# Routing weights of 13 of 16 expert units per step: from TensorE selector products to DMA broadcasts from a DRAM copy

## The chip, the cores and the metric

The kernel runs on one core of one Trainium2 chip. The metric is the device time of the whole program in microseconds (us), the median of several executions. Before the change it is 681.45 us, the median of 3 runs (679.61 to 683.44).

## The reference

x is 8 sequences of 1024 rows of 128 numbers, fp32. From c come six modulation rows per sequence (shift, scale, gate, twice). The block is

```
h = layernorm(x) * (1 + ca) + sa
x = x + ga * attn(h)          # layernorm, Q/K = elu+1, causal linear attention,
                              # output product, layernorm, feed-forward with gelu (128 -> 512 -> 128)
h = layernorm(x) * (1 + cb) + sb
x = x + gb * ffn(h)
```

and ffn is a mixture of 16 small experts (128 -> 64 -> 128) with a shared one:

```
scores = sigmoid(xf @ gate_w.T);  the two best of 4 groups, then the best 4 of their experts
comb[t, e] = scores[t, e] if expert e was chosen for row t, else 0
h = silu(w1[e] xf) * (w3[e] xf)
y = sum over e, i of  h[t, e, i] * w2[e, :, i] * comb[t, e]
z = shared expert, same form, no weight
```

Every row goes through all 16 experts; the routing weight comb multiplies each expert's hidden values, and is 0 for 12 of them.

## The kernel before, in words

The 8 x 1024 rows are cut into 8 steps. A step takes 512 rows (4 tiles of 128) from each of two sequences, q = 0 and q = 1; the linear attention's state is carried from a step to the next. An iteration of the outer loop works on four steps at once: c (the experts of a finished step), s (attention and feed-forward), p (Q, K, V) and m (loads and the first layer norm). There are nine: the first has no c, the last has c alone. The order of the work is written out by hand: each engine has its own stream of instructions, and in each the iteration is a loop over slots n = 0 to 19 in which the parts of c, s, p and m are placed. Semaphores tie the streams together.

Experts are taken two at a time: two experts of 64 hidden values fill 128 partitions, and that is a unit. A step has 8 units and the shared expert for q = 0 (slots 0 to 8), and the same for q = 1 (slots 9 to 17). The values lie transposed, 128 hidden values on partitions by 512 rows. One unit goes like this:

- c_up (L501 on): TensorE makes w1 x into PSUM bank A and w3 x into bank B, three fp32r products each (high and low parts), the helper lines L329, L330, L331. w1 waits until silu of the unit before has read bank A (silu_done), w3 until c_gu of the unit before has read bank B (gu_ready).
- c_silu (L768): ScalarE, g = silu(bank A), 128x512, into one of two buffers.
- c_comb (L519 to L529): TensorE spreads the routing weights of the unit's two experts over 64 partitions each, by one product of a constant 0/1 matrix sel[:, unit, :] with combT, into PSUM bank C. combT is the step's weights transposed, 32 rows (the fp32r part and the rest of each weight) by 2 x 512. It waits until c_hidden of the unit before has read bank C.
- c_gu (L1176): VectorE, gu = bank B x g.
- c_hidden (L1185): VectorE, hid = bank C x gu, one of three buffers.
- c_down (L540): TensorE adds w2 hid to bank Y, for the unit two slots earlier.

Around slot 6 (MLP_SLOT) TensorE runs the feed-forward of step s (L458 to L467), ScalarE its gelus with two table loads, VectorE the statistics and h of step m, and GpSimd six elementwise operations on 128x512 (two more of them per step stand elsewhere). Slots 13 to 17 of VectorE carry the routing of step s in 13 small dependent links (a_route), in between the expert products. The last link gives `parts`, TensorE transposes it in slot 18 (a_parts, L490) into PSUM bank R, and ScalarE copies both halves into combT (L759). SP issues all DMAs in its own order: loads of x, stores of the output, and a copy of X to Xo. The memory for y2 (feed-forward output) is in use between slots 6 and 7 only.

Of the kernel before, what the change touches and what calls it, by code (L numbers as in the profile page):

```python
# [27 lines left out]
P = 128  # L28
# [16 lines left out]
MLP_SLOT = 6  # L45
GF = 4
# [4 lines left out]
def layer_kernel(nc, a):  # L51
# [4 lines left out]
    with ExitStack() as ctx:  # L56
# [13 lines left out]
        sel = sb("sel", [P, UNITS, P], F32R)  # L70
# [57 lines left out]
        combT = sb("combT", [P, 2, W], F32R)  # L128
# [17 lines left out]
        comb = sb("comb", [P, 8, E])  # L146
# [6 lines left out]
        o = sb("o", [P, 2, TILES, D])  # L153
        eqk = [u1[:, q, :, :].rearrange("p t d -> p (t d)") for q in range(2)]
# [39 lines left out]
        cT_in, s_sel = sem("cT_in"), sem("sel_ready")  # L194
        xa_in = [sem("xa_in0"), sem("xa_in1")]
# [45 lines left out]

        def shared_bank(c, q):

            return psR[:, q, :] if c == LAST else psC[:, :]
# [9 lines left out]
        raw_sel = y2[:, :, :].rearrange("p q t -> p (q t)")  # L254
# [26 lines left out]
        def _(sp):  # L281
# [10 lines left out]

            get([(cT[:, :], "cT")], cT_in)
# [32 lines left out]
        def _(pe):  # L326
# [84 lines left out]
            def a_sums(s, t):  # L411
                nums, kv = nums_of(s, t), kv_of(s, t)
                if t == 0:
                    pe.wait_ge(v_ready, 2 * s + 2)
                    pe.wait_ge(state_ready, s + 1)
                    if not (isinstance(s, int) and s == 0):
                        pe.wait_ge(tanh_done, s)
                        pe.wait_ge(combT_ready, s)
                elif s:
# [74 lines left out]
            def c_up(c, n, s):  # L494
# [18 lines left out]
                if not first:  # L513
                    pe.wait_ge(gu_ready, 2 * UNITS * c + UNITS * q + uu)
# [4 lines left out]
            def c_comb(c, n):  # L519
                q, uu = unit(c, n)  # L520
                if uu == UNITS:
# [3 lines left out]
                if c == LAST and n == ALLU + 1:  # L525
                    pe.wait_ge(hid_ready, 2 * ALLU * c + UNITS)
                elif n:
                    pe.wait_ge(hid_ready, 2 * ALLU * c + n)
                pe.matmul(psC[:, :], sel[:, uu, :], combT[:, q, :], start=True, stop=True).then_inc(comb_ps, 1)  # L529
# [126 lines left out]
        def _(act):  # L656
# [77 lines left out]
            def a_y2(s, q):  # L734
                act.wait_ge(f2_ps, 2 * FC * s + FC * q + FC)
                if s == 0:
                    act.wait_ge(s_weights, 3)
                b = seq(s, q)
# [209 lines left out]
        def _(dve):  # L948
# [160 lines left out]
            def a_route(s, link):  # L1109
# [47 lines left out]
                elif link == 11:  # L1157
                    for dst in (comb[:, :, :], parts[:, :, 0:E].bitcast(F32R)):
                        last = dve.scalar_tensor_tensor(out=dst, in0=marked[:, :, 0:E], scalar=CHOSEN / 2,
                                                        in1=score[:, :, :], op0=ALU.is_ge, op1=ALU.mult)  # L1160
                else:
                    dve.tensor_tensor(parts[:, :, E:2 * E], comb[:, :, :], parts[:, :, 0:E],
                                      ALU.subtract).then_inc(parts_ready, 1)
                    return
                last.then_inc(route, 1)


            def c_gu(c, n):
# [5 lines left out]
                i = 2 * UNITS * c + UNITS * q + uu + 1  # L1174
                dve.wait_ge(w3_ps, i)
                dve.tensor_tensor(gu[:, n % 2, :], psB[:, :], g[:, n % 2, :], ALU.mult).then_inc(gu_ready, 1)  # L1176

            def c_hidden(c, n):
# [3 lines left out]
                i = 2 * UNITS * c + UNITS * q + uu + 1  # L1182
                dve.wait_ge(gu_ready, i)
                dve.wait_ge(comb_ps, i)
# [103 lines left out]
            def iteration(c, s, p, m):  # L1288
                for n in range(2 * ALLU + 2):
# [146 lines left out]
```

## Time and profile before

| | |
|---|---|
| median of 3 runs | 681.45 us (679.61 to 683.44) |
| the profiled execution, device time | 683.17 us |
| its span, first to last instruction | 681.4 us |
| mean granted TensorE clock | 0.958 |
| instructions | 8796 |
| TensorE matmul, weight load | 644.9, 424.4 us busy |
| VectorE, ScalarE, GpSimd | 518.4, 299.7, 159.9 us busy |
| moved by DMA | 20.89 MB, mean 31 GB/s |

The profile is one execution. The engine times are sums of instruction times; a matmul's end is modelled and overlaps its follower, so TensorE's busy time and the mean of a product say less than the distance between starts. The chain of work that ended last is followed back from the last instruction through whatever released each step. What a line waited for stands in brackets behind its row as the idle time before it and the releaser.

### The profile page before, as it was taken

The page shows a single profiled execution, that of the slowest core. Times are in us where ns is not written, and L with a number is a line of the kernel's source. Part 1 is how long each engine was busy: PE and PEld are TensorE (multiplying, and loading weights), DVE is VectorE, ACT ScalarE, POOL GpSimd, SP SyncE. Part 2 cuts the span into 40 slices and gives each one's busy share as a digit, 9 for nine tenths or more (in the row PEclk, how much of TensorE's full clock was granted, in tenths as well). Part 3 has the DMA queues.
Part 4 walks back from the last instruction along what each step waited for, and adds up shares of the span by engine and source line. Part 5 has one row for each costly group of instructions (what it writes and reads, how often), then busy time and mean ns, then how long its engine had stood idle before and what let it go on. Part 6 is the DMA issues. An engine that isn't in the chain of part 4 may idle for free.

```text
span 681.4 us, 8796 instructions
## 1 busy us (share of the span) xinstructions
PE 644.9 (95%) x2808; PEld 424.4 (62%) x2808; DVE 518.4 (76%) x1644; ACT 299.7 (44%) x508; POOL 159.9 (23%) x202
## 2 busy tenths in 40 slices
PE   6668799999999999999999999999989997999997
PEld 4444566666666766666666767666656665667664
DVE  7889867988778877988779887988764877267554
ACT  4605635543465345543464344543455433442321
POOL 2445221521143021520143021520150203110000
PEclk9759779999999999999999999999989999899999
DMA  7210300000300030000300030000200011000100
GB/s 240 62 31 1 94 1 0 1 8 9 109 0 1 15 108 2 0 3 15 109 1 0 17 100 10 1 0 16 78 0 0 16 42 37 1 0 16 46 6 27
DMA packets 29647, 20.89 MB, mean 31 GB/s; under 512 B 2144, under 2 KB 27680, under 8 KB 29600
## 3 DMA queue, kind: packets, MB, share of 16 engines
q1 hardware_dynamic: 29600, 20.33, 9.6%
q8 instruction: 22, 0.36, 0.2%
q14 instruction: 25, 0.20, 0.1%
HBM read 11.93 MB, written 4.19 MB: 24 GB/s over the span
## 4 chain that ended last, share of the span: by engine, by line
PE 79%; DVE 10%; ACT 5%; issue 2%; POOL 1%; ACTq 0%; DVEq 0%; POOLq 0%
PE psCY L540 17%; PE psAB L329 11%; PE psAB L331 9%; PE psAB L330 9%; PE psR L467 7%; PE psCY L529 5%; PE psR L429 3%; PE psR L434 2%; PE psR L483 2%; PE psP L408 2%; PE psR L425 2%; PE psR L358 2%; DVE un L969 1%; PE psR L490 1%; PE psP L372 1%
## 5 line engine op out<-in xcount | busy, mean ns | idle before, releaser
L768 ACT ACTIVATE g<-psAB 128x512 f32<-128x512 f32 x128 | 76.4, 597 | 172.7 <-PE psAB L331 171.6
L540 PE MATMUL psCY<-hid,w 128*128 128x512 f32 (+1 forms) x288 | 148.9, 605 | 0.1
L1176 DVE TENSOR_TENSOR gu<-psAB,g 128x512 f32<-128x512 f32 x128 | 87.9, 687 | 71.3 <-ACT g L768 39.8
L329 PE MATMUL psAB<-h_h,w_h 128*128 128x512 f32 x256 | 131.3, 513 | 0.0
L331 PE MATMUL psAB<-h_l,w_h 128*128 128x512 f32 x256 | 102.1, 399 | 0.0
L330 PE MATMUL psAB<-h_h,w_l 128*128 128x512 f32 x256 | 101.7, 397 | 0.0
L1185 DVE TENSOR_TENSOR hid<-psCY,gu 128x512 f32<-128x512 f32 x128 | 88.0, 687 | 10.1 <-PE psCY L529 8.0
L329 PEld LDWEIGHTS psAB<-h_h,w_h 128*128 128x128 f32 x256 | 48.8, 190 | 31.6 <-issue 19.5
L467 PE MATMUL psR<-gf,f 128*128 128x512 f32 x128 | 64.0, 591 | 0.0
L731 ACT ACTIVATE gf<-psAB,f1bias 128x512 f32<-128x512 f32 x64 | 43.1, 686 | 42.6 <-PE psAB L331 30.7
L330 PEld LDWEIGHTS psAB<-h_h,w_l 128*128 128x128 f32 x256 | 49.0, 191 | 20.3 <-issue 14.1
L540 PEld LDWEIGHTS psCY<-hid,w 128*128 128x128 f32 (+1 forms) x288 | 51.4, 190 | 16.1 <-issue 8.6
L529 PE MATMUL psCY<-combT,sel 128*128 128x512 f32 x128 | 56.0, 437 | 0.8 <-ACT combT L759 0.4
L331 PEld LDWEIGHTS psAB<-h_l,w_h 128*128 128x128 f32 x256 | 48.7, 190 | 11.5
L889 POOL TENSOR_TENSOR h_l<-h2T,h_h 128x512 fp32r<-128x512 f32 x16 | 20.6, 1286 | 125.0 <-ACT h_h L750 125.0
L1002 DVE SCALAR_TENSOR_TENSOR h<-u,rstd_x,modr 128x128 f32<-128x128 f32 x64 | 37.2, 644 | 5.7 <-issue 5.6
L329 PE MATMUL psAB<-u2T_h,f_h 128*128 128x512 f32 x48 | 35.8, 747 | 2.7 <-ACT gf L731 2.1
L529 PEld LDWEIGHTS psCY<-combT,sel 128*128 128x128 f32 x128 | 24.3, 190 | 18.2 <-ACT combT L759 6.1
L859 POOL TENSOR_TENSOR ve_x<-mv_x,eps 128x8 f32<-128x8 f32 x16 | 3.4, 210 | 136.9 <-DVE mv_x L963 136.9
L358 PE MATMUL psR<-ident,un 128*128 128x128 f32 x128 | 19.0, 295 | 14.4 <-DVE un L969 14.1
L467 PEld LDWEIGHTS psR<-gf,f 128*128 128x128 f32 x128 | 24.0, 188 | 8.6 <-issue 3.6
L664 ACT ACTIVATE u<-h,shift_h,rstd_h 128x128 f32<-128x128 f32 x52 | 21.4, 485 | 16.8 <-POOL shift_h L865 16.8
(227 smaller groups left out, 1101.2 us busy)
## 6 DMA issues: line engine op xcount, KB each, us to landing
xa<-in_x SPq DMA_DIRECT2D x16, 256.0 KB, 4.1
xb<-in_x SPq DMA_DIRECT2D x16, 256.0 KB, 4.4
Xo<-X SPq DMA_DIRECT2D x8, 512.0 KB, 3.2
out<-o SPq DMA_DIRECT2D x16, 256.0 KB, 2.3
X<-in_w1T SPq DMA_DIRECT2D x1, 512.0 KB, 4.7
Xo<-in_w3T SPq DMA_DIRECT2D x1, 512.0 KB, 5.5
w<-in_w2T SPq DMA_DIRECT2D x1, 512.0 KB, 6.3
y<-in_sel SPq DMA_DIRECT2D x1, 512.0 KB, 5.3
```

The costliest lines, as they stand in the source:

```text
L329: pe.matmul(out, w_h, x_h, start=start, stop=False)
L330: pe.matmul(out, w_l, x_h, start=False, stop=False)
L331: return pe.matmul(out, w_h, x_l, start=False, stop=stop)
L358: last = pe.transpose(bank[:, t * P:(t + 1) * P], src[:, t, :], ident[:, :])
L467: pe.matmul(psR[:, q, :], f2[:, j, :], gf[:, i % GF, :], start=(j == 0), stop=(j == FC - 1)).then_inc(f2_ps, 1)
L529: pe.matmul(psC[:, :], sel[:, uu, :], combT[:, q, :], start=True, stop=True).then_inc(comb_ps, 1)
L540: pe.matmul(psY[:, :], w2[rows, uu, :], hid[rows, n % 3, :], start=(n % ALLU == 0), stop=(n % ALLU == ALLU - 1)).then_inc(w2_ps, 1)
L731: act.activation(gf[:, i % GF, :], (psA, psB)[i % 2][:, :], ACT.Gelu, bias=f1bias[:, i % FC:i % FC + 1]).then_inc(gelu_done, 1)
L768: act.activation(g[:, n % 2, :], psA[:, :], ACT.Silu).then_inc(silu_done, 1)
L1002: last = dve.scalar_tensor_tensor(out=h[:, q, t, :], in0=u[:, q, t, :], scalar=rstd["x"][:, k:k + 1], in1=modr[:, ROW_SA, seq(m, q), :], o ...
L1176: dve.tensor_tensor(gu[:, n % 2, :], psB[:, :], g[:, n % 2, :], ALU.mult).then_inc(gu_ready, 1)
L1185: dve.tensor_tensor(hid[:, n % 3, :], psC[:, :], gu[:, n % 2, :], ALU.mult).then_inc(hid_ready, 1)
```

## The change

Three units of q = 0 (slots 0 to 2) keep the selector product. For the other 13 (SPREAD) the weights reach all partitions by DMA. The routing's last links put the full weights into columns 32 to 47 of `parts`; the transposes bring them to partitions 32 to 47 of bank R; ScalarE copies q = 0 and VectorE q = 1 into combF, a view of 16 partitions of y2. SP writes combF to a tensor comb_rows in DRAM, waits for it, and then fetches for each unit two rows, each broadcast over 64 partitions, into a ring of 8 buffers (cbuf). The two VectorE products of such a unit change places: first gc = g x cbuf (into gu), then hid = bank B x gc. So bank B is read last, and the next w3 waits for hid_ready instead of gu_ready. The order of everything else stays. The first feed-forward product of bank B waits for hid_ready as well.

```
+NSEL = 3
+SPREAD = 2 * UNITS - NSEL
+RING = 8
-        sel = sb("sel", [P, UNITS, P], F32R)
+        sel = sb("sel", [P, NSEL, P], F32R)
-        combT = sb("combT", [P, 2, W], F32R)
+        combT = sb("combT", [P, W], F32R)
+        cbuf = sb("cbuf", [P, RING, W])
-        comb = sb("comb", [P, 8, E])
+        combF = y2[2 * E:3 * E, :, :]
...
 SP
+            def spread(c, first, last):
+                for i in range(first, last):
+                    q, uu = SPREAD_UNITS[i]
+                    r = i % RING
+                    if i >= RING:
+                        sp.wait_ge(gc_ready, SPREAD * c + i - RING + 1)
+                    for k in range(2):
+                        sp.dma_start(cbuf[F * k:F * k + F, r, :],
+                                     a["comb_rows"][2 * uu + k, q, :].partition_broadcast(F)).then_inc(cbuf_in[r], 16)
+            def comb_out(c):
+                for q in range(2):
+                    sp.wait_ge(combF_ready[q], c + 1)
+                if c:
+                    sp.wait_ge(gc_ready, SPREAD * c)
+                sp.dma_start(a["comb_rows"], combF).then_inc(combD_in, 16)
+                sp.wait_ge(combD_in, 16 * c + 16)
+                spread(c, 0, 2)
...
                 if c is not None:
-                    for q in range(2):
-                        sp.wait_ge(out_ready, 2 * c + q + 1)
-                        sp.dma_start(rows_of(out_v, q, c), o[:, q, :, :]).then_inc(stored[q], 16)
+                    spread(c, 2, SPREAD)
+                    sp.wait_ge(out_ready, 2 * c + 1)
+                    sp.dma_start(rows_of(out_v, 0, c), o[:, 0, :, :]).then_inc(stored[0], 16)
+                    if s is not None:
+                        comb_out(s)
+                    sp.wait_ge(out_ready, 2 * c + 2)
+                    sp.dma_start(rows_of(out_v, 1, c), o[:, 1, :, :]).then_inc(stored[1], 16)
                 if s is not None:
                     sp.wait_ge(X_ready, 2 * s + 2)
                     sp.dma_start(Xo[:, :, :, :], X[:, :, :, :]).then_inc(Xo_ready, 16)
+                    if c is None:
+                        comb_out(s)
...
 TensorE
                     if c is not None and j == 1:
-                        pe.wait_ge(gu_ready, 2 * UNITS * c + MLP_SLOT)
+                        pe.wait_ge(hid_ready, 2 * ALLU * c + MLP_SLOT)
...
-                if not first:
-                    pe.wait_ge(gu_ready, 2 * UNITS * c + UNITS * q + uu)
+                if not first and q == 0 and 1 <= uu <= NSEL:
+                    pe.wait_ge(gu_ready, NSEL * c + uu)
+                elif not first:
+                    pe.wait_ge(hid_ready, 2 * ALLU * c + n - (uu == 0) - (uu == 0 and n == ALLU + 1))
...
             def c_comb(c, n):
-                q, uu = unit(c, n)
-                if uu == UNITS:
+                if n >= NSEL:
                     return
...
-                pe.matmul(psC[:, :], sel[:, uu, :], combT[:, q, :], start=True, stop=True).then_inc(comb_ps, 1)
+                pe.matmul(psC[:, :], sel[:, n, :], combT[:, :], start=True, stop=True).then_inc(comb_ps, 1)
...
 ScalarE
-                act.activation(combT[:, :, :], psR[:, :, :], ACT.Copy).then_inc(combT_ready, 1)
+                act.activation(combT[:, :], psR[:, 0, :], ACT.Copy).then_inc(combT_ready, 1)
+                act.activation(combF[:, 0, :], psR[2 * E:3 * E, 0, :], ACT.Copy).then_inc(combF_ready[0], 1)
...
 VectorE
+            def a_combF(s):
+                dve.wait_ge(parts_ps, s + 1)
+                dve.tensor_copy(combF[:, 1, :], psR[2 * E:3 * E, 1, :]).then_inc(combF_ready[1], 1)
...
                 (c_gu)
+                if n >= NSEL:
+                    i = spread_index(q, uu)
+                    dve.wait_ge(cbuf_in[i % RING], 2 * 16 * ring_fills(c, i % RING, i))
+                    dve.tensor_tensor(gu[:, n % 2, :], g[:, n % 2, :], cbuf[:, i % RING, :], ALU.mult).then_inc(gc_ready, 1)
+                    return
...
                 (c_hidden)
+                if n >= NSEL:
+                    dve.wait_ge(gc_ready, SPREAD * c + spread_index(q, uu) + 1)
+                    dve.wait_ge(w3_ps, 2 * UNITS * c + UNITS * q + uu + 1)
+                    dve.tensor_tensor(hid[:, n % 3, :], psB[:, :], gu[:, n % 2, :], ALU.mult).then_inc(hid_ready, 1)
+                    return
...
                     if s is not None and n == 18:
                         c_gu(s, 0)
+                        a_combF(s)
```

## Rows read from the trace of the kernel before

**Rows 1.** The page: busy us by engine; the chain that ended last.

```profile
PE 644.9 (95%) x2808; PEld 424.4 (62%) x2808; DVE 518.4 (76%) x1644; ACT 299.7 (44%) x508; POOL 159.9 (23%) x202
...
PE 79%; DVE 10%; ACT 5%; issue 2%; POOL 1%; ACTq 0%; DVEq 0%; POOLq 0%
```

**Rows 2.** Groups by form: busy us, mean ns | idle before; last row from the timeline.

```profile
L529 PE MATMUL psCY<-combT,sel 128*128 128x512 f32 x128 | 56.0, 437 | 0.8 <-ACT combT L759 0.4 <-DVE hid L1172 0.2
...
L759 ACT ACTIVATE combT<-psR 128x1024 fp32r<-128x1024 f32 x8 | 8.2, 1024 | 18.1 <-PE psR L490 18.1
...
41.58 0.67 DVE L1284 TENSOR_TENSOR f_l<-g,f_h 128x512 fp32r<-128x512 f32 x1
```

**Rows 3.** Windows: busy us of PE, PEld, DVE, ACT, POOL; clock, DMA share, GB/s.

```profile
321.70:398.50 76.80, 76.63 (x347) 50.67 (x346) 61.87 (x201) 36.44 (x62) 19.06 (x24) 1.00 0.09 28
398.50:477.00 78.50, 78.31 (x358) 51.49 (x357) 66.47 (x210) 37.13 (x63) 20.45 (x27) 1.00 0.09 28
632.30:681.40 49.10, 44.54 (x160) 28.47 (x160) 24.91 (x36) 12.74 (x21) 1.28 (x1) 0.97 0.08 27
```

**Rows 4.** Chain in order of time, one unit in slot 16: start us, us, what.

```profile
388.25 0.86 PE psCY L540 x2
...
390.51 0.23 PE psCY L529
390.74 0.86 PE psCY L540 x2
```

**Rows 5.** Timeline of one unit, slot 15: start us, us, engine, instruction [idle before <-releaser].

```profile
310.34 0.40 PE L329 MATMUL psAB<-h_h,w_h 128*128 128x512 f32 x1
...
310.54 0.60 ACT L768 ACTIVATE g<-psAB 128x512 f32<-128x512 f32 x1 [1.89 <-PE psAB L331]
...
311.31 0.69 DVE L1176 TENSOR_TENSOR gu<-psAB,g 128x512 f32<-128x512 f32 x1 [0.48 <-PE psAB L331]
...
312.04 0.69 DVE L1185 TENSOR_TENSOR hid<-psCY,gu 128x512 f32<-128x512 f32 x1
```

**Rows 6.** Timeline, unit 6's gu and TensorE's next w3, step that gates rows.

```profile
439.16 0.68 DVE L1176 TENSOR_TENSOR gu<-psAB,g 128x512 f32<-128x512 f32 x1
...
440.24 0.40 PE L330 MATMUL psAB<-h_h,w_l 128*128 128x512 f32 x1
```

**Rows 7.** Timeline: first gelus and TensorE behind them; hidden 9 and its follower.

```profile
348.83 1.27 ACT L731 ACTIVATE gf<-psAB,f1bias 128x512 f32<-128x512 f32 x2
...
349.57 0.51 PE L329 MATMUL psAB<-u2T_h,f_h 128*128 128x512 f32 x1
...
370.86 0.66 DVE L1185 TENSOR_TENSOR hid<-psCY,gu 128x512 f32<-128x512 f32 x1
...
371.57 0.51 PE L529 MATMUL psCY<-combT,sel 128*128 128x512 f32 x1
```

**Rows 8.** Timeline of VectorE and GpSimd in the feed-forward slot.

```profile
356.57 5.30 DVE L1002 SCALAR_TENSOR_TENSOR h<-u,rstd_x,modr 128x128 f32<-128x128 f32 x4 [2.82 <-issue]
361.80 0.68 DVE L1176 TENSOR_TENSOR gu<-psAB,g 128x512 f32<-128x512 f32 x1
...
360.46 1.27 POOL L885 TENSOR_TENSOR xg<-xg,xb 128x512 f32<-128x512 f32 x1
```

**Rows 9.** Timeline and window: two idle times of TensorE, the clock after one.

```profile
61.92 0.50 PE L329 MATMUL psAB<-u2T_h,f_h 128*128 128x512 f32 x1 [1.63 <-ACT gf L731]
62.26 0.40 PE L330 MATMUL psAB<-u2T_h,f_l 128*128 128x512 f32 x1
...
501.67 1.97 PE L358 MATMUL psR<-ident,un 128*128 128x128 f32 x8 [2.40 <-DVE un L969]
...
502.00:504.50 2.50, 2.50 (x11) 1.98 (x9) 1.86 (x4) 0.65 (x1) 2.03 (x2) 0.50 0.00 0
```

**Rows 10.** DMA: issue on SP's queue (start, us); issues by tensor (KB, us to landing).

```profile
12.53 0.44 SPq L291 DMA_DIRECT2D y<-in_sel  x1
...
ob_row<-in_o_b SPq DMA_DIRECT2D x1, 64.0 KB, 2.9
```

More of the change, by code:

```diff
@@ L194, in layer_kernel @@
         cT_in, s_sel = sem("cT_in"), sem("sel_ready")
+        combF_ready = [sem("combF_ready0"), sem("combF_ready1")]
+        combD_in, gc_ready = sem("combD_in"), sem("gc_ready")
+        cbuf_in = [sem(f"cbuf_in{r}") for r in range(RING)]
         xa_in = [sem("xa_in0"), sem("xa_in1")]
@@ L240, in unit, with spread_index, ring_fills @@
             return n // ALLU, n % ALLU
+        SPREAD_UNITS = [(0, uu) for uu in range(NSEL, UNITS)] + [(1, uu) for uu in range(UNITS)]
+        def spread_index(q, uu):
+            return UNITS * q + uu - NSEL
+        def ring_fills(c, r, i):
+            return c * len(range(r, SPREAD, RING)) + i // RING + 1
         def shared_bank(c, q):
@@ L253, in layer_kernel @@
         raw_sh = hid
-        raw_sel = y2[:, :, :].rearrange("p q t -> p (q t)")
+        raw_sel = y2[:, 0, 0:NSEL * P]
         raw_qk = wqk
@@ L418, in a_sums @@
                         pe.wait_ge(combT_ready, s)
+                        pe.wait_ge(combF_ready[0], s)
+                        pe.wait_ge(combF_ready[1], s)
                 elif s:
@@ L524, in c_comb @@
                     pe.wait_ge(combT_ready, c + 1)
-                if c == LAST and n == ALLU + 1:
-                    pe.wait_ge(hid_ready, 2 * ALLU * c + UNITS)
-                elif n:
+                else:
                     pe.wait_ge(hid_ready, 2 * ALLU * c + n)
-                pe.matmul(psC[:, :], sel[:, uu, :], combT[:, q, :], start=True, stop=True).then_inc(comb_ps, 1)
+                pe.matmul(psC[:, :], sel[:, n, :], combT[:, :], start=True, stop=True).then_inc(comb_ps, 1)
             def c_down(c, n, s):
@@ L737, in a_y2 @@
                     act.wait_ge(s_weights, 3)
+                elif q == 0:
+                    act.wait_ge(combD_in, 16 * s)
                 b = seq(s, q)
@@ L1157, in a_route @@
                 elif link == 11:
-                    for dst in (comb[:, :, :], parts[:, :, 0:E].bitcast(F32R)):
+                    for dst in (parts[:, :, 2 * E:3 * E], parts[:, :, 0:E].bitcast(F32R)):
                         last = dve.scalar_tensor_tensor(out=dst, in0=marked[:, :, 0:E], scalar=CHOSEN / 2,
@@ L1161, in a_route @@
                 else:
-                    dve.tensor_tensor(parts[:, :, E:2 * E], comb[:, :, :], parts[:, :, 0:E],
+                    dve.tensor_tensor(parts[:, :, E:2 * E], parts[:, :, 2 * E:3 * E], parts[:, :, 0:E],
                                       ALU.subtract).then_inc(parts_ready, 1)
@@ L1173, in c_gu @@
                     return
-                i = 2 * UNITS * c + UNITS * q + uu + 1
-                dve.wait_ge(w3_ps, i)
+                if n >= NSEL:
[3 more added lines that the diff above has]
+                    return
+                dve.wait_ge(w3_ps, 2 * UNITS * c + uu + 1)
                 dve.tensor_tensor(gu[:, n % 2, :], psB[:, :], g[:, n % 2, :], ALU.mult).then_inc(gu_ready, 1)
@@ L1181, in c_hidden @@
                     return
-                i = 2 * UNITS * c + UNITS * q + uu + 1
-                dve.wait_ge(gu_ready, i)
-                dve.wait_ge(comb_ps, i)
+                if n >= NSEL:
[3 more added lines that the diff above has]
+                    return
+                dve.wait_ge(gu_ready, NSEL * c + uu + 1)
+                dve.wait_ge(comb_ps, NSEL * c + uu + 1)
                 dve.tensor_tensor(hid[:, n % 3, :], psC[:, :], gu[:, n % 2, :], ALU.mult).then_inc(hid_ready, 1)
@@ L1406 @@
     row = np.arange(P)[:, None, None]
-    spread = (row % E == 2 * np.arange(UNITS)[:, None] + index // F) & (row < 2 * E)
+    spread = (row % E == 2 * np.arange(NSEL)[:, None] + index // F) & (row < 2 * E)
     arrays = {
@@ L1432 @@
     a["out"] = nc.dram_tensor("out", arrays["x"].shape, F32, kind="ExternalOutput").ap()
+    a["comb_rows"] = nc.dram_tensor("comb_rows", (E, 2, W), F32, kind="Internal").ap()
     layer_kernel(nc, a)
```

## The prediction

> **What bounds the kernel now.** I read the page first. TensorE is busy 95% of the span (granted clock 0.958), VectorE 76%, and the chain that ended last is 79% TensorE [rows 1]. So removing TensorE work should pay, if nothing stands right behind it. The 128 selector products have a mean of 437 ns in the list of groups [rows 2], but their ends are modelled and overlap; the chain in order of time gives their real price. In a saturated stretch one unit runs from one down product to the next, 388.25 to 390.74, 2.49 us: 0.86 for the down product (two records), 0.23 for the selector product, and the other 1.40 is six expert products of 0.23 [rows 4]. A selector product costs 0.23 us, not 0.44.
>
> Second, the stretches of single steps. A loaded step (321.7 to 398.5) has TensorE 76.6 of 76.8 us and VectorE 61.9; one that also gates modulation rows has VectorE 66.5 of 78.5; the last one, which only finishes units, 24.9 of 49.1 [rows 3]. VectorE at 80 to 85% in a loaded step, in strict order, is the thing to watch. Third, the timeline of one unit and the places where VectorE is already late.
>
> **The change, part by part.** Times are against the profiled execution, 683.17 us (span 681.4); the median of the runs shown is 681.45, 1.7 less.
>
> *Removed:* 13 of 16 selector products in each of 8 steps, 104 x 0.235 (0.23 and its spacing) = 24.4 us of TensorE. This is the upper end.
>
> *The latency that replaces it.* Before, bank B is free for the next w3 product when `gu` (L1176) has read it; afterwards only when the last product, the new `hidden`, has. And `hidden` needs `gc` = g x weights, which needs silu. Count from E, the end of w1 of a unit, which is the start of its w3. Silu starts at 310.54 when w3 starts at 310.34 (+0.20) and takes 0.60; a VectorE product takes 0.69 and its dependent follows 0.04 later (311.31, 312.04) [rows 5]; TensorE's next product starts 0.17 us after a release (gu at 439.16 ends 439.84; the second of three products at 440.24, less 0.23, is 440.01) [rows 6]. So the next w3 can't start before E + 0.20 + 0.60 + 0.03 + 0.69 + 0.04 + 0.69 + 0.17 = E + 2.42, plus any routing link A between the two VectorE products (0 to 0.21). TensorE itself is ready at E + 0.70 + 0.86 + 0.70 = E + 2.26. The stall moves w3 but not w1 of that unit, so two units take 2.42 + A + 2.26: 2.34 to 2.45 us a unit against 2.49 before and 2.26 unhindered. In a steady run a removed product is worth 0.04 to 0.15, not 0.235.
>
> *gc itself:* both inputs in SBUF. The nearest row is L1284, the same shape from SBUF, 0.67 us, against 0.69 with PSUM [rows 2, 5]. I take 0.69; VectorE's work is otherwise unchanged.
>
> *Slot by slot through a loaded step.* Units 3 and 4: other TensorE work lies between, `hidden` is early; 2 x 0.235 = 0.47 gained. Unit 5: TensorE afterwards waits for ScalarE's first gelus (start 348.83, 0.69 each, so 349.52; TensorE goes on at 349.57) [rows 7]; that chain starts at silu 5 and holds nothing removed. `hidden` 5 now comes behind the two splits and delays the second feed-forward bank about half a us, which this same wait covers. Net 0. Unit 6: VectorE is held by its h products until 361.80 [rows 8]; `hidden` 6 then ends at 363.22, w3 of unit 7 starts at 363.39 and not 363.04, 0.35 late, of which the missing selector product of unit 7 gives 0.235 back: 0.1 lost. In the three steps that gate rows gu 6 already is what w3 waited for [rows 6]; one more product behind it is 0.73 and 0.235 comes back: 0.5 lost. Units 9 to 11: `hidden` 9 ends at 371.52 and the selector product of unit 10 at 371.57 already waited for it [rows 7]; now w3 of unit 10 waits, 0.7 us of work behind instead of 0.23; it comes back before the transposes, which wait for the third normalisation. Net 0. Unit 12: silu 11 is late behind ScalarE's normalisation; estimate 0.1 lost. Units 13 to 16 by the loop above, links included: 0.4 gained. The combT copy is 512 columns instead of 1024, 1.02 us each before [rows 2], about 0.6 for half; but a second copy of the 16 rows stands behind it: 0.15 gained for the selector product, nothing for the one after. VectorE's copy of the other half (about 0.69, before the h statistics) delays ScalarE's u1 by 0.6 and is covered by about half a us of slack in front of w1 of unit 2, which has no removed product before it.
>
> Sum: -0.47 + 0.1 + 0.1 - 0.4 - 0.15, about -0.8 in the two plain steps (1.6), -0.4 in the three that gate rows (1.2).
>
> *The two steps without a new x block* (c = 5, 6) wait for VectorE at unit 5 already: TensorE idle 2.40 us at 501.67 while GpSimd works, and the clock then falls to 0.50 for 2.5 us [rows 9]. There `gc` 5 stands under GpSimd's multiplications; price about 0.65 plus 0.25 for the later bank; gained elsewhere about 1.4 since VectorE is light later. 0.5 each, 1.0.
>
> *Last step:* no links, VectorE half idle: 11 units x 0.15, and two at full value: 2.1.
>
> Total 1.6 + 1.2 + 1.0 + 2.1 = 5.9: 683.2 becomes 677.3, and the median 681.45 becomes **675.5 us**. The bounds are 24.4 gained, and, from below, the costs in rivals two and three.
>
> *DMAs.* Per step one write of 64 KB and 26 broadcasts of 128 KB. SP spends 0.44 us on each issue and the next comes 0.48 after the last; the broadcast of one row over partitions (ob_row, 64 KB) landed in 2.9 us [rows 10]. With the copies done at T: write landed about T + 2.9, the four for units 3 and 4 issued by T + 4.8, landed by T + 7.7; unit 3 needs them some 12.5 us after T (in the timeline of that step copies would end about 321.8, gu 3 starts at 334.3): 5 us of cover. The twelve that fill the ring go behind the output store, the X copy, a wait for the store and the loads of x, from about T + 9.5, and end near T + 18; unit 5 needs the first at T + 22. Later ones run eight units ahead. What stands behind SP's wait for `gc` is the first output store, needed a step later. In the last step the cover is about 1 us only. Cost taken: 0; if each were 2 us slower, the last step would lose 1 to 2.
>
> *GpSimd and two SBUF inputs.* Row: h products (two SBUF inputs, four operations) took 5.30 us under GpSimd's multiplications, 1.3 for each 128 columns, where 512 columns take 0.69 without GpSimd [rows 5, 8], while gu, with PSUM as one input, never shows this. The Trainium skill, "SBUF — State Buffer", section "Who interferes with whom", says that a VectorE instruction with two SBUF inputs and a GpSimd instruction that reads SBUF exclude each other; by that rule, and the trace agrees, `gc` is exposed where `gu` was not. By my timeline it meets GpSimd once in each of the two c = 5, 6 steps; in the others GpSimd's last multiplication ends at 361.73, just before `gc` 6 [rows 8].
>
> **Rivals.**
> 1. *TensorE stays the only bound*: 24.4 us, 657. For it: 95% busy. Against: the 2.42 loop and the waits at units 6, 9 and 12. 8%.
> 2. *No change*: the places where VectorE and ScalarE are late set every loaded step, and only the last one gains, 2 us: 679.5. 20%.
> 3. *Slower: GpSimd's operations hold `gc`.* Eight GpSimd operations of 1.3 us a step are 10.4 of 77 us, 14%. If arrivals fall anywhere and not where I put them, 13 `gc` meet about 2 of them, 0.65 to 1.3 us each, and now w3 waits directly for the result. The point from which it decides is unit 6: if `gc` 6 meets the last gating multiplication, it waits 1.3 us on the path, in every one of 7 steps, and with the second meeting 2 us: 14 - 6 = 8 slower, 689. For it: rows 8. Against: the h products in front of gc 6 end when GpSimd ends. A related worse end: a TensorE wait above 2.4 us brings the half clock [rows 9], some 2 us more each; after 1.63 us it did not fall (61.92, the next product 0.34 later) [rows 9]. 20%.
>
> **How the numbers follow.** Forecast 52%, rivals 8, 20 and 20. The forecast's own range is 669 to 679. About 0.5% (3.4 us) is what this measurement tells from no change: faster than 678.0 is nearly all of the forecast (48) and rival 1: 0.56; within: rival 2 and the rest: 0.22; slower: 0.22. The range reaches into both: 663 to 689.
>
> **What would show it.** L529 x24; the unit in a steady run at 2.34 to 2.45 and w3 (the second L329) with idle released by VectorE's hidden; in the last step the same near 2.34. Units 3 and 4 each 0.235 shorter. At unit 7 and 10 a wait of w3. gc at 0.69, and longer only at unit 5 of c = 5, 6. No VectorE wait on a DMA. Wrong if the steady unit is 2.26 (rival 1), if gc has a mean above 0.8 (rival 3), or if VectorE waits on cbuf.

## The result

The kernel after takes 674.49 us (median; 668.8 to 677.84), the kernel before beside it 682.32. The ratio is 0.9881, with a 95% interval of 0.9848 to 0.9915: 1.2% faster. Against 681.45, the median shown before, 675.5 was forecast. The profiled execution took 672.56 us, of which the span is 670.8, against 683.17 and 681.4 before.

The page of the kernel after: busy time by engine, the shares of the chain that ended last by engine, groups of instructions (busy us, mean ns | idle before them, and what ended it), and DMA issues (KB, us to landing).

```profile
PE 622.8 (93%) x2704; PEld 402.4 (60%) x2704; DVE 521.6 (78%) x1652; ACT 300.0 (45%) x516; POOL 162.7 (24%) x202
...
PE 70%; DVE 18%; issue 4%; ACT 3%; POOL 2%; DVEq 0%; ACTq 0%; POOLq 0%
...
L373 PE MATMUL psAB<-h_h,w_h 128*128 128x512 f32 x256 | 134.8, 526 | 11.9 <-DVE hid L1242 11.1
L1230 DVE TENSOR_TENSOR gu<-g,cbuf 128x512 f32<-128x512 f32 x104 | 73.2, 704 | 59.8 <-ACT g L816 59.6
...
L373 PEld LDWEIGHTS psAB<-h_h,w_h 128*128 128x128 f32 x256 | 48.8, 191 | 55.2 <-DVE hid L1242 26.0
L1242 DVE TENSOR_TENSOR hid<-psAB,gu 128x512 f32<-128x512 f32 x104 | 71.7, 689 | 5.7 <-PE psAB L375 3.6
...
cbuf<-comb_rows SPq DMA_DIRECT2D x208, 128.0 KB, 3.0
```

TensorE has 104 products less (x2808 to x2704; [rows 1] before) and 22.1 us less busy time; the span lost only 10.6. VectorE's share of the chain went from 10% to 18%. The other two rows to look at are L373's: the first matmul of a w3 product now stands behind `hid` for 11.1 us, its weight load for 26.0. The product of two SBUF inputs, `gu<-g,cbuf` (gc, L1230), has a mean of 704 ns. VectorE never waits for the broadcasts, 3.0 us to landing each (the median).

Now step by step, from the first selector product of a step to that of the next (columns as in [rows 3]).

```profile
87.47:165.31 77.84, 75.45 (x332) 48.66 (x330) 65.44 (x207) 36.57 (x63) 19.65 (x24) 0.97 0.21 62
165.31:240.91 75.60, 73.94 (x335) 47.78 (x334) 62.34 (x202) 36.50 (x64) 19.36 (x24) 1.00 0.25 75
240.91:318.54 77.63, 75.43 (x334) 49.13 (x334) 65.66 (x206) 36.61 (x64) 19.66 (x24) 0.98 0.24 73
318.54:394.17 75.63, 73.97 (x334) 47.79 (x333) 62.35 (x202) 36.51 (x64) 19.38 (x24) 1.00 0.24 74
394.17:470.36 76.19, 73.96 (x334) 47.81 (x333) 65.61 (x206) 36.51 (x64) 19.67 (x24) 1.00 0.24 74
470.36:547.46 77.10, 74.02 (x334) 47.74 (x333) 53.87 (x164) 36.50 (x64) 17.39 (x20) 1.00 0.22 66
547.46:623.86 76.40, 70.91 (x294) 45.55 (x293) 48.00 (x145) 28.10 (x48) 12.74 (x14) 0.96 0.21 67
623.86:670.80 46.94, 42.08 (x148) 25.29 (x147) 24.85 (x36) 12.99 (x22) 1.28 (x1) 0.97 0.32 103
```

The rows are steps c = 0 to 7. The plain step c = 3 is 75.63 and was 76.80 [rows 3]; the last is 46.94 and was 49.06, its start taken at the selector product. The gating step c = 4 is 76.19 and was 77.03. c = 2, of the same work, is 77.63: its clock is 0.98, and we come back to it. c = 5 and 6 together went from 156.81 to 153.50, and all of that in c = 5 (80.48 to 77.10; 76.33 to 76.40 in c = 6). c = 0 has 2.1 us less, and that is mostly the clock: behind its first selector product it stood at 0.50 for some 7 us in the trace before, and for 0.7 in this one.

Two units of the last step of the kernel after. Each row is start us, us, engine, instruction [idle before <-releaser]; the matmuls shown are the first of each w3 product.

```profile
655.37 0.50 PE L373 MATMUL psAB<-h_h,w_h 128*128 128x512 f32 x1
655.53 0.60 ACT L816 ACTIVATE g<-psAB 128x512 f32<-128x512 f32 x1 [1.67 <-PE psAB L375]
656.16 0.69 DVE L1230 TENSOR_TENSOR gu<-g,cbuf 128x512 f32<-128x512 f32 x1 [0.85 <-ACT g L816]
...
656.89 0.69 DVE L1242 TENSOR_TENSOR hid<-psAB,gu 128x512 f32<-128x512 f32 x1
...
657.72 0.41 PE L373 MATMUL psAB<-h_h,w_h 128*128 128x512 f32 x1
...
660.02 0.50 PE L373 MATMUL psAB<-h_h,w_h 128*128 128x512 f32 x1
```

silu, gc and hidden stand behind one another without a gap, and the next w3 starts 0.14 after hidden's end. The period is 2.35 and 2.30 here, (662.39 - 655.37) / 3 = 2.34 over three units: the loop of the prediction, whose 2.42 is 2.35 here because its two ends are shorter (0.16 and 0.14 where it took 0.20 and 0.17).

### The profile page after: what moved, and what is told of

It reads as the page before. It is cut to its first block, busy times and chain, and to the rows that moved or that the text cites. A ratio compares the mean times of both kernels' runs of the same rounds, so it can differ in the third digit from the quotient of the medians.

```text
span 670.8 us, 8842 instructions
## 1 busy us (share of the span) xinstructions
PE 622.8 (93%) x2704; PEld 402.4 (60%) x2704; DVE 521.6 (78%) x1652; ACT 300.0 (45%) x516; POOL 162.7 (24%) x202
## 4 chain that ended last, share of the span: by engine, by line
PE 70%; DVE 18%; issue 4%; ACT 3%; POOL 2%; DVEq 0%; ACTq 0%; POOLq 0%
PE psCY L585 16%; PE psAB L373 10%; PE psAB L375 8%; PE psAB L374 8%; PE psR L513 5%; PE psR L475 3%; DVE hid L1242 2%; DVE h L1050 2%; PE psR L529 2%; PE psR L402 2%; PE psR L480 2%; PE psP L452 2%; PE psR L471 2%; PE psR L536 1%; PE psP L416 1%
## 5 line engine op out<-in xcount | busy, mean ns | idle before, releaser
L373 PE MATMUL psAB<-h_h,w_h 128*128 128x512 f32 x256 | 134.8, 526 | 11.9 <-DVE hid L1242 11.1
L1230 DVE TENSOR_TENSOR gu<-g,cbuf 128x512 f32<-128x512 f32 x104 | 73.2, 704 | 59.8 <-ACT g L816 59.6
L373 PEld LDWEIGHTS psAB<-h_h,w_h 128*128 128x128 f32 x256 | 48.8, 191 | 55.2 <-DVE hid L1242 26.0
L1242 DVE TENSOR_TENSOR hid<-psAB,gu 128x512 f32<-128x512 f32 x104 | 71.7, 689 | 5.7 <-PE psAB L375 3.6
L373 PE MATMUL psAB<-u2T_h,f_h 128*128 128x512 f32 x48 | 35.8, 745 | 2.1 <-ACT gf L776 2.1
L907 POOL TENSOR_TENSOR ve_x<-mv_x,eps 128x8 f32<-128x8 f32 x16 | 5.8, 361 | 123.6 <-DVE mv_x L1011 123.6
L709 ACT ACTIVATE u<-h,shift_h,rstd_h 128x128 f32<-128x128 f32 x52 | 21.4, 483 | 22.1 <-POOL shift_h L913 22.1
L402 PEld LDWEIGHTS psR<-ident,un 128*128 128x128 f32 x128 | 17.0, 158 | 18.9 <-DVE un L1017 14.1
L910 POOL TENSOR_TENSOR rstd_x<-ve_x,expo 128x8 f32<-128x8 f32 x16 | 26.9, 1680 | 0.0
```

The costliest lines, as they stand in the source:

```text
L373: pe.matmul(out, w_h, x_h, start=start, stop=False)
L402: last = pe.transpose(bank[:, t * P:(t + 1) * P], src[:, t, :], ident[:, :])
L910: pool.tensor_tensor(rstd[name][:, :], ve[name][:, :], expo[:, :], ALU.pow).then_inc(rstd_done[name], 1)
L1230: dve.tensor_tensor(gu[:, n % 2, :], g[:, n % 2, :], cbuf[:, i % RING, :], ALU.mult).then_inc(gc_ready, 1)
L1242: dve.tensor_tensor(hid[:, n % 3, :], psB[:, :], gu[:, n % 2, :], ALU.mult).then_inc(hid_ready, 1)
```

## The experiments

The theory after the result: the transfers cost nothing, and what TensorE's saved 24.4 us did not bring is lost because bank B is released by `hidden`, behind silu and gc, instead of by `gu`. The rivals: VectorE's and ScalarE's order sets the step anyway; or the traffic costs something. Ratios are to the kernel before, run beside each.

### The release of bank B: two ways to bring it forward

*The old order of the two products,* weights still by DMA:

```diff
- gu  = g * cbuf       # gc_ready
- hid = psB * gu       # releases bank B
+ gu  = psB * g        # releases bank B
+ hid = gu * cbuf
```

> The weights still come by DMA (13 of 16 units per step), but VectorE's two products stand in the old order: gu = bank B x g, then hidden = gu x weights, and the next w3 product waits for gu again. TensorE and VectorE do exactly the work of the changed kernel. Theory A (the later release of bank B by hidden ate much of the gain): the next w3 may start at E + 1.69 instead of E + 2.42, so TensorE at E + 2.26 is the bound: a unit of the last step takes 2.26 and not 2.33, the last step 46.1 us and not 46.94; the waits of w3 for hidden at units 7 and 10 shrink by about 0.7 each, part of which is lost again behind them; 0.4 to 0.8 us a loaded step, 668 to 671 against 674.5 for the changed kernel (ratio to before 0.980 to 0.984). Rival B (VectorE's strict order and ScalarE set the step, whichever product releases the bank): only the last step gains, 673.7, ratio 0.987. Rival C (hidden later behind its weights): slower than the changed kernel.

Measured: 667.94 us, ratio 0.9795 (0.9765 to 0.9825): theory A, 0.06 us below the low end of its range, and 6.6 us below the kernel after. A plain step gained 0.63 (75.00 against 75.63) and the last step 0.5. Some 2.9 of the 6.6 us are not the steps themselves but two falls of TensorE's clock, which the trace of the kernel after has and this one has not; we come to them below.

*Two banks,* new order kept:

```diff
- product(psB, w3...)
+ product(psC if n > NSEL and n % 2 == 0 else psB, w3...)   # and waits for hidden n-2
```

With it the wait for the last gelu moves from w3 of unit 6, now in bank C, to w3 of unit 7.

> The changed order of the products is kept, but from the fourth unit of a step on w3 products go alternately to bank B and bank C (free of selector products there), so w3 of a unit waits for hidden of the unit before the last but one instead of the last. All work as in the changed kernel. Theory A: the 2.42 loop is gone (unit 2.26), and w3 waits nowhere for the hidden just before: 666 to 671, ratio 0.976 to 0.983, like or a little better than the old order. Rival B: w1, down and the second feed-forward bank then wait for the same VectorE products, and only the last step gains: 673.7, ratio 0.987.

Measured: 665.26 us, ratio 0.9747 (0.9720 to 0.9774), below the expected range by 0.7. The same stretches of its trace, a plain step, a gating step and the last:

```profile
316.82:391.40 74.58, 73.56 (x334) 48.10 (x333) 62.42 (x202) 36.49 (x64) 19.51 (x24) 1.00 0.25 75
391.40:466.37 74.97, 73.59 (x335) 48.11 (x334) 65.70 (x206) 36.50 (x64) 19.80 (x24) 1.00 0.24 75
618.11:664.40 46.29, 41.44 (x148) 25.92 (x147) 24.86 (x36) 12.98 (x22) 1.28 (x1) 0.99 0.32 104
```

1.05, 1.22 and 0.65 us less than the kernel after. VectorE has the same work, so rival B falls: it was not VectorE's time but the release. Counted at w1 of the units in c = 3, the 1.05 are 0.29 at unit 7, 0.13 between there and unit 12, 0.1 at unit 12, and 0.5 at units 13 to 16: the small delays of the steady run bring most, and the longest wait (1.23, unit 10) least. A unit of the last step:

```profile
651.50 0.39 PE L377 MATMUL psAB<-h_h,w_h 128*128 128x512 f32 x1
...
653.74 0.39 PE L377 MATMUL psCY<-h_h,w_h 128*128 128x512 f32 x1
...
655.99 0.39 PE L377 MATMUL psAB<-h_h,w_h 128*128 128x512 f32 x1
```

2.24 and 2.25 us from w3 to w3: the "2.26 unhindered" of the prediction. Of 24.4 us this kernel realises 17.0. What is left went mostly into waits that the products had covered: in a plain step TensorE now stands 0.34, 0.35 and 0.32 us at the feed-forward bank and the transposes of `un`, where the kernel before shows no idle of TensorE above 0.15 in c = 3.

### The traffic

Ring filled once at the start, with rows of x; the 64 KB write and the 26 broadcasts of each step not issued.

> Leaves out the real weights: the ring of eight buffers is filled once, in the beginning, with rows of x, and neither the write of the 16 rows to DRAM nor the 26 broadcasts of a step are issued; every engine's work is that of the changed kernel. Theory A (the transfers cost nothing, they land before they are needed): the same as the changed kernel, 674.5 within 1.5 us, ratio to before 0.987 to 0.990. Rival D (the transfers cost something, by VectorE's or ScalarE's wait for them, by the queue on SP that also loads x, or by taking SBUF's time from the engines): 1 to 3 us a step, 8 to 20 in all, 655 to 667.

Measured: 673.77 us, ratio 0.9864 (0.9827 to 0.9902), within the noise of after (0.9881). The traces say it more sharply: c = 1 takes 75.62 here and 75.60 in the kernel after, the last step 46.92 and 46.94. Rival D falls for transfers as they are now placed. How near the edge they are, two kernels with two banks and fewer selector products show:

```diff
- NSEL = 3
+ NSEL = 2        # and, in the other, 1
```

> Changed order, two banks, and only 2 of 16 units a step by selector product: 14 by DMA, the first of them needed one unit (2.3 us) sooner. All of the reference's work. Theory A (the transfers have some 5 us of cover in the loaded steps and 3 in the last, TensorE is the bound): 8 x 0.235 = 1.9 us off, 663.4, ratio 0.970 to 0.974. Rival H (the first broadcasts come late, VectorE waits for cbuf): 0.5 to 1.5 us a step lost, 665.3 to 672.

> Changed order, two banks, 2 of 16 units a step by selector product, again, for a profile and beside the kernel with one: theory A 663.4 to 664.4, plain steps 74.59 less 0.235 = 74.35, no wait of VectorE for cbuf; rival H: such waits, above all in the last step.

> Two banks, and only 1 of 16 units a step by selector product: 15 by DMA, the first needed 4.6 us sooner than in the changed kernel. All of the reference's work. Cover by the trace of the changed kernel: the first four broadcasts are issued by T + 4 and landed by T + 7 or so; unit 1 needs them at about T + 8 in the loaded steps. Theory A: 16 x 0.235 = 3.8 us less TensorE, of which the last step gives some back as VectorE waits there for cbuf, 1.5 to 2 us once: 663 to 664.5, ratio 0.970 to 0.975, like two products. Rival H (they come late in each step): VectorE waits for cbuf in all eight steps, 666 or more.

With two products: 664.39 (0.9723, 0.9687 to 0.9758) and, run again, 662.52 (0.9707, 0.9678 to 0.9736); plain steps are 74.37, as expected. It has the lowest medians here, but neither interval parts it from two banks alone (0.9720 to 0.9774), and its last step is 1.4 us longer (47.69). With one product: 673.01 (0.9849), slower by some 9 us, and not for the unit that I had watched. Its trace at the start of c = 2, first SP's queue (issues), then VectorE:

```profile
244.01 0.34 SPq L331 DMA_DIRECT2D comb_rows<-y  x1
245.96 2.37 SPq L322 DMA_DIRECT2D cbuf<-comb_rows  x4
...
249.01 0.51 SPq L363 DMA_DIRECT2D Xo<-X  x1
253.08 0.93 SPq L308 DMA_DIRECT2D xa<-in_x  x2
254.06 1.05 SPq L308 DMA_DIRECT2D xb<-in_x  x2
255.16 1.16 SPq L322 DMA_DIRECT2D cbuf<-comb_rows  x2
...
249.80 0.69 DVE L1236 TENSOR_TENSOR gu<-g,cbuf 128x512 f32<-128x512 f32 x1 [0.97 <-DMA cbuf<-comb_rows]
...
261.72 0.69 DVE L1236 TENSOR_TENSOR gu<-g,cbuf 128x512 f32<-128x512 f32 x1 [5.51 <-DMA cbuf<-comb_rows]
```

Unit 1 waits 0.97; unit 2 not; unit 3 waits 5.51, because its broadcasts stand behind SP's wait for the X copy and the loads of x and are issued at 255.16 only. In all VectorE waits 28.9 us for cbuf, 12 times, in seven of the eight steps. Rival H held, mainly by the place in the queue: only two units' broadcasts go ahead of those loads. The transfer had a part too, as the second of unit 3's broadcasts, right behind the loads, took 5.9 us to land and not 3.0. In the repeated run with two products VectorE waits three times, 4.9 us, all in the last step: rival H holds there too, for that step alone.

### The price of a product in either order

TensorE still makes the 13 selector products a step, unused, in their old places (extra work, 24.4 us); once with the new order, once with the old:

```diff
+ pe.wait_ge(hid_ready, ...)          # as before
+ pe.matmul(psC, sel[n % NSEL], combT)
```

> The changed kernel, in which TensorE still makes 13 selector products a step, in their old places and behind the wait for hidden that they had, into bank C, where no one reads them (unused extra work of 104 x 0.235 = 24.4 us of TensorE). The difference to the next kernel is the order of VectorE's two products alone. Theory A (the changed order costs where w3 then waits, and the products fill the steady unit anyway, E + 2.49 against E + 2.42): only the waits at units 7 and 10 are left as a cost, 0.3 to 0.7 us in each of seven steps, 684 to 688, ratio 1.003 to 1.008. Rival E (TensorE's time is worth its full price, another cost hid the rest): 674.5 + 24.4 = 699, ratio 1.025.

> The old order of VectorE's two products, weights by DMA, and TensorE still makes the 13 selector products a step, unused (extra work of 24.4 us). What differs from the kernel before is only what the spreading by DMA brings: the two extra copies of 16 rows, the half-size copy of combT, the write to DRAM, 208 broadcasts and SP's waits. Theory A: these cost nothing, 682.3 within 1.5 us, ratio 0.998 to 1.002; and so the old order without the products, measured at 667.9, shows what 24.4 us of TensorE are worth there: 14.4. Rival D (the copies or transfers cost something that the earlier run without traffic didn't show, as the copies of 16 rows were in it too): 684 to 690.

Measured: 685.96 us, ratio 1.0061 (1.0030 to 1.0091), and 683.24, ratio 1.0031 (1.0005 to 1.0057). The first is theory A; the second is within the 1.5 us of it in its time and 0.1% over in its ratio. So

- the order alone, with products kept: 2.7 us slower in the medians. The two intervals overlap, so it rests on the traces (the plain step c = 3, first the new order, then the old):

```profile
323.90:401.58 77.68, 76.62 (x348) 50.36 (x347) 62.77 (x202) 36.60 (x64) 19.28 (x24) 1.00 0.25 73
...
321.57:398.66 77.09, 76.78 (x347) 50.63 (x347) 62.78 (x202) 36.49 (x64) 19.91 (x24) 1.00 0.24 73
```

- taking the products out: 11.5 us with the new order (685.96 to 674.49), 15.3 with the old (683.24 to 667.94). In a plain step it is the same with both, 77.68 - 75.63 = 2.05 and 77.09 - 75.00 = 2.09. Most of the difference between 11.5 and 15.3 is again the two falls of the clock in the kernel after, 2.9 us by its trace;
- all that spreading by DMA brings with it in the old order: 1.0 us (a plain step is 77.1 and not 76.8; a cause comes out below, and it isn't the traffic).

In a plain step a TensorE product is worth 0.16 us, in the whole 0.11 to 0.15, and rival E (its full 0.235) falls.

### Where unit 10 comes in, and the clock

In the kernel after, w3 of unit 10 waits for hidden 9. TensorE's timeline in c = 2 and in c = 3:

```profile
290.72 0.50 PE L373 MATMUL psAB<-h_h,w_h 128*128 128x512 f32 x1 [1.22 <-DVE hid L1242]
...
293.00 0.63 PE L374 MATMUL psAB<-h_h,w_l 128*128 128x512 f32 x1
293.43 0.63 PE L375 MATMUL psAB<-h_l,w_h 128*128 128x512 f32 x1
...
367.83 0.50 PE L373 MATMUL psAB<-h_h,w_h 128*128 128x512 f32 x1 [1.23 <-DVE hid L1242]
...
370.12 0.39 PE L374 MATMUL psAB<-h_h,w_l 128*128 128x512 f32 x1
370.35 0.40 PE L375 MATMUL psAB<-h_l,w_h 128*128 128x512 f32 x1
```

The same wait; behind the first the matmuls come 0.43 us apart, behind the second 0.23. Three windows of the same trace, in c = 2, 0 and 3 (columns as above; the clock is the third number from the end):

```profile
292.66:295.90 3.24, 3.24 (x11) 2.60 (x11) 1.59 (x6) 2.42 (x6) 0.00 (x0) 0.55 0.00 0
139.36:142.61 3.25, 3.25 (x9) 2.40 (x9) 1.64 (x5) 2.54 (x6) 0.00 (x0) 0.50 0.00 0
370.91:374.20 3.29, 3.29 (x18) 2.33 (x17) 1.94 (x3) 2.90 (x6) 0.00 (x0) 1.00 0.00 0
```

In c = 2 and c = 0 the clock is at 1.2 GHz behind the wait (0.50; 0.55 where the window holds a little of the faster stretch), in c = 3 at 2.4. A fall costs about 1.45 us: 77.63 against 76.19 for the same work. The kernel without traffic has the same five waits, and its clock fell in c = 0 and c = 3 (77.12 there, against 75.63). So, the changed kernel with this one wait taken away:

```diff
- product(psB, w3...)
+ product(psC if n == ALLU + 1 else psB, w3...)
```

> The changed kernel, in which the w3 product of unit 10 alone goes to bank C, so the wait of 1.22 us for hidden of unit 9 is gone; all other units share bank B as in the changed kernel. Theory A': the step itself gains little by it, 0 to 0.3 us, as the transposes behind wait for the third normalisation (in the two-bank kernel these came only 0.2 sooner); but no idle of 1.2 us is left after which the granted clock fell to 0.50 in one or two steps of a run (1.5 us each): 670 to 673, ratio 0.982 to 0.986, no fall of the clock in steps 1 to 4. Rival R (the wait itself is the cost, nothing behind it takes the gain back): 1.0 a step, 667 to 669. Rival S (the clock falls as before): 674 to 675.

Measured: 671.05 us, ratio 0.9830 (0.9804 to 0.9856): theory A', though the interval just touches that of the kernel after (from 0.9848). Its plain step is 75.73 (after: 75.63), so the step itself gains nothing by it; the 1.2 us come back at the transposes. But from 98 us until c = 6 no window of its trace is below full clock. The other traces agree for c = 0 to 4: the kernels that wait 1.2 us or more in the same place in all five steps (after, without traffic, and the one with unit 9 turned round, below) fell once or twice, those that don't never did. That is one trace of each. The wait isn't enough by itself: in c = 5 and 6 of the kernel after it is there too (1.22) without a fall behind it, and the kernel with one selector product stood idle for 1.69 and 2.85 us elsewhere and kept its clock. What decides between the steps stays open.

### Why two banks beat the old order

The kernel with both remedies:

> Both remedies: the old order (gu = bank x g, hidden = gu x weights) and w3 in two banks alternately. All work as in the changed kernel. Theory A (with two banks TensorE is bound by nothing on VectorE's side in the plain steps, so the order no longer matters): as two banks alone, 665.3 within 1.5 us, ratio 0.973 to 0.977. Rival F (hidden now reads two SBUF inputs and is held by GpSimd's work, mean 0.744 us against 0.690, and the down product waits for it): 667 to 669. Rival G (the units where w3 still waited gain again): 662 to 663.5.

Measured: 666.89 us, ratio 0.9784 (0.9751 to 0.9816). Plain steps are 75.01 and not 74.59, and 75.00 too for the old order with one bank. So the order does matter. What stands there in its trace, in c = 3, is the start of GpSimd's chain for the third normalisation (three rows), and beside it VectorE (three rows):

```profile
362.98 0.56 POOL L916 TENSOR_TENSOR ve_X<-mv_X,eps 128x8 f32<-128x8 f32 x1 [9.05 <-DVE mv_X L1020]
363.50 0.20 POOL L917 TENSOR_TENSOR negm_X<-mv_X,minus 128x8 f32<-128x8 f32 x1
363.66 1.64 POOL L919 TENSOR_TENSOR rstd_X<-ve_X,expo 128x8 f32<-128x8 f32 x1
...
362.82 0.66 DVE L1248 TENSOR_TENSOR hid<-gu,cbuf 128x512 f32<-128x512 f32 x1
...
364.21 0.69 DVE L1248 TENSOR_TENSOR hid<-gu,cbuf 128x512 f32<-128x512 f32 x1
365.34 0.86 DVE L1026 TENSOR_SCALAR un<-X,mv_X,rstd_X 128x128 f32<-128x128 f32 x3 [0.44 <-POOL rstd_X L919]
```

GpSimd's ve_X, 128x8, takes 0.56 us, to the end of the VectorE product with two SBUF inputs, where it takes 0.20 with two banks alone, and `un` waits for the chain. Neither theory A nor rival F has it: 666.9 lies at the border of both, and the engine that is held on the path is GpSimd, which neither named. To test it, two banks and the new order with unit 9 alone turned round:

```diff
+ if n == ALLU and c != LAST:
+     gu = bank * g;  hid = gu * cbuf     # unit 9 only
```

> Two banks as before; in unit 9 of each step but the last, alone, VectorE's two products stand in the old order, so that hidden 9 reads two SBUF inputs (gu and weights) just when GpSimd begins its chain for the third normalisation. Same work, same places. In the trace of the old order with two banks that chain's first operation took 0.56 us and not 0.20, and un came 0.4 later. Theory P (a VectorE operation with two SBUF inputs holds GpSimd's): ve_X 0.56, un about 0.35 later, a plain step 74.9 us and not 74.59, seven times: 2.4 us, 667.6, ratio 0.977 to 0.981. Rival Q (what cost 0.43 a step in the old order is the later hidden in front of the down products of all units): one unit shows at most 0.05 a step, ve_X stays 0.20, 665.5.

Measured: 673.38 us, ratio 0.9873 (0.9841 to 0.9905), far above either expectation. Its c = 3, GpSimd and VectorE:

```profile
367.41 0.56 POOL L913 TENSOR_TENSOR ve_X<-mv_X,eps 128x8 f32<-128x8 f32 x1 [9.11 <-DVE mv_X L1017]
367.93 0.65 POOL L914 TENSOR_TENSOR negm_X<-mv_X,minus 128x8 f32<-128x8 f32 x1
368.54 1.64 POOL L916 TENSOR_TENSOR rstd_X<-ve_X,expo 128x8 f32<-128x8 f32 x1
...
367.25 0.66 DVE L1253 TENSOR_TENSOR hid<-gu,cbuf 128x512 f32<-128x512 f32 x1
367.82 0.69 DVE L1240 TENSOR_TENSOR gu<-g,cbuf 128x512 f32<-128x512 f32 x1
...
370.22 1.11 DVE L1023 TENSOR_SCALAR un<-X,mv_X,rstd_X 128x128 f32<-128x128 f32 x4 [0.98 <-POOL rstd_X L916]
```

Theory P, twice over: hidden 9 and gc 10 now stand back to back, both with two SBUF inputs, and hold two GpSimd operations (0.56 and 0.65; 0.20 each with two banks alone). `un` is late by 0.98, TensorE's transposes wait 1.27 us, a plain step takes 75.5 (+0.94), and the clock fell once, in c = 2. I had counted one held operation, not the two that the pair covers. Seven times 0.94 and one fall of 1.45 are 8.0; the medians differ by 8.1. (This pair of profiles differs by 6.0 only: from c = 0 on it is 8.8, and 2.8 go the other way before the first selector product of c = 0.) Theory P had the mechanism right and less than half of its size.

The kernel with the old order and the products kept shows the same: ve_X 0.56, `un` waiting 0.29 for rstd_X, and a plain step longer by 0.3. That is enough for the 1.0 us that it lies over the kernel before; no run takes it away alone.

The kernel after has this too, at another place: gc (488.61) holds the start of GpSimd's chain for the second normalisation, in each of c = 0 to 6. The row is from c = 5.

```profile
488.77 0.56 POOL L907 TENSOR_TENSOR ve_x<-mv_x,eps 128x8 f32<-128x8 f32 x1 [9.32 <-DVE mv_x L1011]
```

In the kernel before it takes 0.20. In c = 6 `un` waits 0.36 longer for it (1.13 against 0.77); in a plain step TensorE loses no more than 0.06 up to the unit behind.

The Trainium skill, "SBUF — State Buffer", section "Who interferes with whom", says that a VectorE instruction with two SBUF inputs and a GpSimd one that reads SBUF exclude each other, and that the one which starts first keeps the other out for its whole length. With VectorE first the rows agree (0.56, 0.65). With rstd_X first they don't: the product at 364.21, two SBUF inputs, took its plain 0.69 us in the middle of rstd_X's 1.64.

## Why the prediction was right, and where it missed

*The cover of each removed product.* "A removed product is worth 0.04 to 0.15, not 0.235" in the steady run: the last step took 2.34 a unit and gained 2.12 (2.1 forecast). Units 3 and 4 gained 0.23 each (w1 of unit 5 stands 0.47 earlier after the first selector product of c = 3). Units 13 to 16 gained 0.45 (0.4).

*Units 5 and 6* were mis-sized. I took unit 5's product at nothing, hidden by the wait for the gelus, and 0.1 lost at unit 6. But the VectorE chain that sets unit 6 starts from the same products: its h products end 0.69 earlier than before, unit 5's 0.235 included (357.95 after 318.54, against 361.80 after 321.70 [rows 8]). w3 of unit 7 is 0.47 earlier where 0.12 was forecast. The product of unit 7 came on top: 0.60 instead of 0.37 gained by w1 of unit 8. In the gating step c = 4, w3 of unit 7 does wait for hidden 6 (0.57), and 0.25 is lost there where 0.5 was forecast.

*Units 9 to 12*: the wait of w3 10 is there (1.23), and was paid back before the transposes, as forecast: w1 of unit 12 stands 0.60 earlier, as w1 of unit 8 did. Unit 12 was mis-sized by 0.23: 0.1 lost was forecast, and w1 of unit 13 stands 0.73 earlier, 0.13 gained. What I did not forecast is the fall of the clock behind it. I had excluded it by one row, 1.63 us of idle without a fall [rows 9]. That was one case; here the clock fell after 1.2 us in two steps of seven. The other half of that sentence, that a wait above 2.4 us brings the half clock, fails too: at `un` in c = 5 the old order with products kept stood for 2.40 us and the old order without them for 2.86, both without a fall.

*combT*: 0.15 forecast, 0 measured; from the first transpose of `parts` to the first selector product it is 2.30 us in both. The copy is shorter (0.60, not 1.02), but the selector product stands 0.95 behind the shared unit's down product in both (321.70 after 320.75, 318.54 after 317.59), so the copy is not what it was short of.

*The plain step* gained 1.17 to 1.20 where 0.8 was forecast, the gating step 0.84 where 0.4 was: about 0.23 from units 5 and 6 and 0.23 from unit 12, less combT's 0.15, in both.

*c = 5 and 6*: 3.3 us and not 1.0, 3.4 in c = 5 and nothing in c = 6. gc 5 under GpSimd's operation came as forecast in both, with 1.77 us, 1.1 over its plain time where 0.65 was forecast. But in c = 5 `un` in front of it (four operations) took 3.03 us and not 5.05. It started at 491.12, before GpSimd's multiplication of 491.48; in the kernel before it started at 496.57, behind one that began at 496.44. Its four operations then met more of GpSimd's. Which comes first is a matter of 0.4 us in arrival, and the term can't be carried over. That these 2 us hang on it is read from two traces and not tested. With `un` earlier TensorE stood idle for 0.81 us in front of the transposes and not for 2.40, and the half clock behind them [rows 9] did not come: the step's clock is 1.00, and it was 0.98.

```profile
475.53:556.01 80.48, 78.06 (x347) 51.75 (x346) 53.72 (x157) 36.44 (x62) 16.65 (x20) 0.98 0.06 20
```

At least 1.2 of the 3.4 us are that fall: the old order with products kept has the same `un` and the same 2.40 of idle, no fall, and 79.29 for the step. In c = 6, `un` started first in both kernels. There the half clock lasted about 3.4 us longer than before (the step's clock is 0.96, and was 0.98), and w3 of unit 5 waited 0.86 for hidden 4, which was not forecast; the two took back what the other units gained.

*DMAs at nothing*: shown, by the kernel without traffic. The cover came about as forecast: gc of unit 3 begins at 331.17, 12.6 us after the copies, and the four broadcasts were issued by 322.91 and had landed by 325.16, 6.0 us ahead (5 forecast). In the last step VectorE waits for none either, but closely: the second broadcast of unit 5 landed at 635.24, 0.65 us before its gc (about 1 forecast). What is tight is the queue behind SP's loads, which the kernel with one selector product ran into.

*The sum.* 5.9 us against 7.8 in the medians (682.32 less 674.49; 10.6 in this pair of profiles, of which (7 - 0.7) / 2, about 3, is the clock at the start of c = 0). The forecast of 675.5 came within 1.0 us of the result because terms that were too small (c = 5 and 6 by 2.3; units 5, 6 and 12, less combT, by 0.4 in each plain and gating step, 2.1 in five) stand against a cost that was missing: the clock, two falls of 1.45 us. 5.9 + 4.4 - 2.9 is 7.4. That they nearly cancel is luck, and so is part of the 2.3, where the clock fell otherwise than before. The mechanism, and the size of the steady run and of the last step, are not luck. Rival 1 (657) is excluded by waits that the runs removed one by one. Rival 2 falls by every loaded step. Rival 3 has its mechanism, but not its place: gc has a mean of 704 ns, not above 800, and gc 6 never met one of GpSimd's long operations: only gc 5 of c = 5 and 6 took more than 0.75 us.

## What to carry to other kernels

Work taken from the engine that bounds is worth what the bank's release leaves of it: ask which instruction frees the bank, and how many stand in front of that one. When a change moves the release behind a longer chain, look for a second bank, often one that the change itself has freed; here it brought 9 of the 16.6 us that were missing, some 3 of them by keeping TensorE's clock up. The longest wait in a trace need not be the one that costs most. The broadcasts by DMA cost nothing here as long as nothing that waits stood ahead of them in their queue.

## What the runs showed of the hardware

- A VectorE product of 0.69 us held 128x8 operations of GpSimd, on the path to a normalisation: two in a row cost a step 0.94 us.
- TensorE's granted clock went from 2.4 to 1.2 GHz after an idle time of 1.22 us in two steps and not in the five others of the same kernel, about 1.45 us each; in other kernels it stayed up after 2.40, 2.85 and 2.86 us.
- An unused selector product costs a plain step 0.16 us, with either release chain, although its spacing is 0.235.
- The 128 KB broadcast of a row from DRAM to 64 partitions landed in 3.0 us (5.9 right behind the loads of x), and 208 of them, with a DMA share of 0.25 in a loaded step against 0.09 without, slowed nothing that could be measured.
